# Criss-cross attention: V stored in two layouts, and transfers of eight rows

**Profile.** The page is one execution under the profiler, slowest core; times in us unless marked ns, Lnnn a source line. Parts: engine busy times, 40 slices in busy tenths (PEclk is TensorE's granted clock), DMA queues, the critical chain, the costliest instruction groups (busy, mean ns, idle before and its releaser), DMA issues.

```text
span 4016.8 us, 80516 instructions
## 1 busy us (share of the span) xinstructions
PE 3198.6 (80%) x26268; PEld 2108.6 (52%) x26268; DVE 2124.6 (53%) x3288; ACT 1267.3 (32%) x3106; POOL 2144.7 (53%) x2004
## 2 busy tenths in 40 slices
PE   0899977677699996866669999576767999876766
PEld 0344446666544444756644444475654444466665
DVE  8667688222366668622246766852224555693222
ACT  0233336222133334722203333462221333363222
POOL 0789830444488981044458988014446898503444
PEclk9999988666699997976669999797667999977666
DMA  9677720999967771299987776149997555307999
GB/s 364 222 234 236 234 90 27 341 342 343 357 211 229 240 229 43 93 340 347 350 313 225 241 228 214 34 142 350 348 345 245 153 160 152 109 24 270 358 353 341
DMA packets 892069, 951.64 MB, mean 237 GB/s; under 512 B 45920, under 2 KB 571232, under 8 KB 891232
## 3 DMA queue, kind: packets, MB, share of 16 engines
q1 hardware_dynamic: 552944, 680.64, 51.7%
q10 hardware_dynamic: 338928, 268.76, 19.9%
HBM read 678.71 MB, written 270.53 MB: 236 GB/s over the span
## 4 chain that ended last, share of the span: by engine, by line
PE 53%; DMA 24%; DVE 10%; issue 6%; ACT 3%; POOL 2%; SPq 2%; DVEq 0%; ACTq 0%; POOLq 0%
PE banks L451 49%; DMA region_w<-v_scratch 13%; DMA region_w<-x_dram 6%; POOL region_c L430 2%; DMA feed_tiles<-v_scratch 2%; DVE region_b L896 2%; DVE region_c L904 2%; DMA region_a<-x_dram 2%; DVE region_c L926 2%; PE banks L476 1%; DVE region_b L998 1%; SPq L382 1%; ACT region_c L713 1%; SPq L385 1%; ACT region_c L727 1%
## 5 line engine op out<-in xcount | busy, mean ns | idle before, releaser
L451 PE MATMUL banks<-region_w,region_b 128*128 128x512 f16 x6144 | 1408.8, 380 | 8.9 <-issue 8.9
L430 POOL TENSOR_TENSOR region_c<-region_c,region_w 128x512 f32<-128x512 f32 x368 | 464.6, 1263 | 1431.2 <-ACT region_c L727 1147.3
L1011 DVE SCALAR_TENSOR_TENSOR region_c<-banks,region_c 128x512 f32<-128x512 f32 x512 | 354.1, 692 | 1180.8 <-PE banks L451 705.8
L451 PEld LDWEIGHTS banks<-region_w,region_b 128*128 128x128 f16 x6144 | 596.4, 98 | 722.4 <-issue 45.4
L451 PE MATMUL banks<-region_b,region_w 128*128 128x128 f16 (+1 forms) x6144 | 674.8, 271 | 128.3 <-DMA region_w<-v_scratch 57.9
L451 PE MATMUL banks<-region_a,region_w 128*128 128x128 f16 x4416 | 494.4, 294 | 280.4 <-DMA region_w<-v_scratch 279.8
L451 PEld LDWEIGHTS banks<-region_b,region_w 128*128 128x128 f16 x6144 | 445.2, 104 | 330.7 <-issue 132.1
L451 PEld LDWEIGHTS banks<-region_a,region_w 128*128 128x128 f16 x4416 | 404.1, 135 | 369.9 <-DMA region_w<-v_scratch 291.5
L409 POOL TENSOR_SCALAR region_b<-region_b,vectors 128x512 f32<-128x512 f32 x496 | 561.4, 1143 | 25.6 <-POOL region_b L404 25.6
L866 DVE SCALAR_TENSOR_TENSOR region_b<-banks,region_b 128x512 f16<-128x512 f32 x512 | 352.3, 688 | 408.6 <-ACT region_b L658 404.7
L658 ACT ACTIVATE region_b<-banks 128x512 f16<-128x512 f32 x512 | 306.9, 599 | 824.1 <-PE banks L451 824.1
(11 more groups left out here) (109 smaller groups left out, 3774.3 us busy)
## 6 DMA issues: line engine op xcount, KB each, us to landing
region_b<-x_dram SPq DMA_DIRECT2D x224, 1024.0 KB, 6.8
region_w<-v_scratch SPq DMA_DIRECT2D x752, 256.0 KB, 4.8
v_scratch<-region_b ACTq DMA_DIRECT2D x128, 1024.0 KB, 9.1
out_dram<-region_c ACTq DMA_DIRECT2D x512, 256.0 KB, 5.2
region_w<-x_dram SPq DMA_DIRECT2D x368, 256.0 KB, 5.3
feed_tiles<-v_scratch SPq DMA_DIRECT2D x272, 256.0 KB, 5.1
feed_tiles<-x_dram SPq DMA_DIRECT2D x144, 256.0 KB, 5.3
region_a<-x_dram SPq DMA_DIRECT2D x16, 2048.0 KB, 15.3
```

Of the source, the lines that this page charges most:

```text
L430: nc.gpsimd.tensor_tensor(part, part, x_feed[t], ALU.add).then_inc(x_added, 1)
L451: last = pe.matmul(dst, left[a](k), right[c](k), start=(at == 0), stop=(at == len(passes) - 1))
L1011: nc.vector.scalar_tensor_tensor(out=part, in0=bank4[:, s].rearrange("p (r n) -> p r n", r=R), scalar=ATT_DOWN, in1=part, op0=ALU.mult, op ...
```

**Timings so far.**

| | before |
|---|---|
| time, median of three runs | 4020.07 us (4019.47 to 4029.04) |
| profiled execution: its time, its span | 4018.6 us, 4016.8 us |
| TensorE matmul busy | 3198.6 us (80%) |
| GpSimd busy | 2144.7 us (53%) |
| VectorE busy | 2124.6 us (53%) |
| ScalarE busy | 1267.3 us (32%) |
| DMA, mean over the span | 237 GB/s, 951.64 MB |
| chain that ended last | PE 53%, DMA 24%, DVE 10% |

**Reference program.**

```python
q = proj(Wq, bq); k = proj(Wk, bk); v = proj(Wv, bv)      # of _gn(x), 1x1 convolutions
e_row = jnp.einsum('bchw,bchi->bihw', q, k)
e_col = jnp.where(diag, -jnp.inf, jnp.einsum('bchw,bcjw->bjhw', q, k))
attn = jax.nn.softmax(jnp.concatenate([e_row, e_col], axis=1), axis=1)
a_row, a_col = (attn[:, :w], attn[:, w:])
out = jnp.einsum('bihw,bchi->bchw', a_row, v) + jnp.einsum('bjhw,bcjw->bchw', a_col, v)
return x + out
```

**Modification.** Attention's transfers (V, x and the output) take eight rows or columns, 512 KB, where they took four; six buffers take the place of seven. V is stored twice: `v_scratch` is read for the columns, and `v_rows_scratch`, in which the rows of one pixel column lie side by side, is read for the rows. In the projection one load brings x for two groups, in two halves by channel, and the statistics loads take eight rows of half the channels. Matmuls, evictions and additions keep their sizes.

```diff
-    FEED = 7
+    FEED = 6
+    FR = 8
+    V_PAD = 8
-        v_dram = nc.dram_tensor("v_scratch", [H, KC, W, 2 * P], F16).ap()
+        v_dram = nc.dram_tensor("v_scratch", [NG, KC, R, W, 2 * P], F16).ap()
+        v_rows_dram = nc.dram_tensor("v_rows_scratch", [KC, W, H + V_PAD, 2 * P], F16).ap()
...
-                sp.dma_start(stat_tile[s], x_pix[b + 1][:, :, bass.ds((i * NS + s) * PIX, PIX)]
+                sp.dma_start(stat_tile[s].rearrange("p k n -> p (k n)").rearrange("p (k n) -> p k n", k=KC // 2),
+                             x_pix[b + 1][:, s * KC // 2:(s + 1) * KC // 2, lanes_at(i * NS * PIX, NS * PIX)]
                              ).then_inc(stat_in[s], 16)
...
-                def x_load(i, s):
-                    sp.wait_ge(parts_ready[s], b * NI + i + 1)
-                    sp.dma_start(x_tile[s], x_pix[b][:, :, bass.ds((i * NS + s) * PIX, PIX)]).then_inc(x_in[s], 16)
+                def x_load(i, q):
+                    if not isinstance(i, int):
+                        for s in range(NS):
+                            sp.wait_ge(parts_ready[s], b * NI + i)
+                    for half in range(2):
+                        ks = slice(half * KC // 2, (half + 1) * KC // 2)
+                        at = 0 if isinstance(i, int) and i > 0 or not isinstance(i, int) else PIX
+                        sp.dma_start(x_pair[q][:, ks, at:NS * PIX],
+                                     x_pix[b][:, ks, lanes_at(i * NS * PIX + at, NS * PIX - at)]).then_inc(x_in[q], 16)
...
-                            chunk = v_dram[:, bass.ds(c, 1)].rearrange("h a w n -> h (a w) n")
-                            src = chunk.rearrange("h w n -> w h n") if d == 0 else chunk
-                            sp.dma_start(v_feed[t].rearrange("p r t c -> p r (t c)"), src[:, rows]
-                                         ).then_inc(feed_in[t], 16)
+                            if d == 0:
+                                src = v_rows_dram[bass.ds(c, 1), :, rows].rearrange("a w r n -> (a w) r n")
+                            else:
+                                src = v_dram[:, bass.ds(c, 1), :, rows].rearrange("g a r w n -> g (a r) (w n)")
+                            sp.dma_start(v_feed[t].rearrange("p r t c -> p (r t c)"), src).then_inc(feed_in[t], 16)
...
-                    act.dma_start(v_dram[lanes_at((i * NS + s) * R, R)].rearrange("r k w c -> w (r k) c"),
-                                  v_tile[s].rearrange("p r k t c -> p (r k) (t c)")).then_inc(v_stored[s], 16)
+                    rows = lanes_at((i * NS + s) * R, R)
+                    act.dma_start(v_rows_dram[:, :, rows].rearrange("k w r n -> w k (r n)"),
+                                  v_tile[s].rearrange("p k r t c -> p k (r t c)")).then_inc(v_stored[s], 16)
+                    act.dma_start(v_dram[lanes_at(i * NS + s, 1)].rearrange("g k r w c -> w (g k r) c"),
+                                  v_tile[s].rearrange("p k r t c -> p (k r) (t c)")).then_inc(v_stored[s], 16)
...
-                        act.dma_start(out_chunk[b][c][:, u * R:(u + 1) * R, :], acc[:, u * R:(u + 1) * R, :]
-                                      ).then_inc(acc_out[s], 16)
+                        act.dma_start(out_chunk[b][c][:, f * FR:(f + 1) * FR, :], acc[:, f * FR:(f + 1) * FR, :]
+                                      ).then_inc(acc_out[f % S], 16)
```

More of the change, by code:

```diff
@@ L86, in criss_cross_program @@
         bv_s, norm_scale, norm_bias = (vectors[:, 3 + j * KC:3 + (j + 1) * KC] for j in range(3))
-        feed_tiles = sb("feed_tiles", [P, 2 * PIX], F32)
+        feed_tiles = sb("feed_tiles", [P, 4 * FR * W], F32)
         small = sb("small", [P, 12, KC], F32)
@@ L104, in criss_cross_program @@
         b32 = region_b[:].bitcast(F32)
-        x_tile = [b32[:, s * KC * PIX:(s + 1) * KC * PIX].rearrange("p (k n) -> p k n", k=KC) for s in range(NS)]
+        x_pair = [t.rearrange("p (k n) -> p k n", k=KC) for t in (b32[:, 0:NS * KC * PIX], feed_tiles[:])]
         o = NS * XT
@@ L110, in criss_cross_program @@
         o += NS * XT
-        v_tile = [region_b[:, o + s * XT:o + (s + 1) * XT].rearrange("p (r k t c) -> p r k t c", r=R, k=KC, t=2)
+        v_tile = [region_b[:, o + s * XT:o + (s + 1) * XT].rearrange("p (k r t c) -> p k r t c", r=R, k=KC, t=2)
                   for s in range(NS)]
@@ L154, in criss_cross_program @@
         wqk_low = region_w[:, o + KC * P:o + 2 * KC * P].rearrange("p (k n) -> p k n", k=KC)
-        VT = R * 2 * P
-        IN_W = 5
-        assert IN_W * VT <= WLEN and IN_W + 2 == FEED and VT == 2 * PIX
+        VT = FR * 2 * P
+        IN_W = 2
+        assert IN_W * VT <= WLEN and IN_W + 4 == FEED
         feed = ([region_w[:, t * VT:(t + 1) * VT] for t in range(IN_W)] +
-                [feed_tiles[:, t * PIX:(t + 1) * PIX].bitcast(F16) for t in range(FEED - IN_W)])
-        v_feed = [t.rearrange("p (r t c) -> p r t c", r=R, t=2) for t in feed]
+                [feed_tiles[:, t * FR * W:(t + 1) * FR * W].bitcast(F16) for t in range(FEED - IN_W)])
+        v_feed = [t.rearrange("p (r t c) -> p r t c", r=FR, t=2) for t in feed]
         x_feed = [t.bitcast(F32) for t in feed]
@@ L176, in criss_cross_program @@
         w_in = sem("w_in")
-        x_in = [sem(f"x_in{s}") for s in range(NS)]
+        x_head = sem("x_head")
+        x_in = [sem(f"x_in{q}") for q in range(2)]
         stat_in = [sem(f"stat_in{s}") for s in range(NS)]
@@ L239, in criss_cross_program @@
         BANK_PROJ, BANK_SCORE, BANK_ATT = NG, NT, KC * 2 * NT
-        STORED = 16 * NT
-        FEEDS = [("v", 1, u) for u in range(NG)]
-        for u in range(NG):
+        PER = FR // R
+        NF = NG // PER
+        STORED = 16 * NF // S
+        FEEDS = [("v", 1, u) for u in range(NF)]
+        for u in range(NF):
             FEEDS += [("x", 0, u), ("v", 0, u)]
@@ L332, in image @@
             def image(b, more):
-                def x_load(i, s):
-                    sp.wait_ge(parts_ready[s], b * NI + i + 1)
-                    sp.dma_start(x_tile[s], x_pix[b][:, :, bass.ds((i * NS + s) * PIX, PIX)]).then_inc(x_in[s], 16)
-                x_load(0, 0)
+                def x_load(i, q):
[7 more added lines that the diff above has]
+                                     x_pix[b][:, ks, lanes_at(i * NS * PIX + at, NS * PIX - at)]).then_inc(x_in[q], 16)
+                for s in range(NS):
+                    sp.wait_ge(parts_ready[s], b * NI + 1)
+                stand(sp, "sp")
+                sp.dma_start(x_pair[0][:, :, 0:PIX], x_pix[b][:, :, 0:PIX]).then_inc(x_head, 16)
                 for s in range(S):
@@ L341, in image @@
                 sp.dma_start(region_w[:], w_dram).then_inc(w_in, 16)
-                x_load(0, 1)
+                x_load(0, 0)
+                x_load(1, 1)
                 if more:
[L344 to L351, removed]
+                    for s in range(NS):
+                        stat_load(b, 0, s)
+                with sp.Fori(1, NI // 2) as j:
+                    for q in range(2):
+                        x_load(j * 2 + q, q)
+                        if more:
+                            for s in range(NS):
+                                stat_load(b, j * 2 + q - 1, s)
                 if more:
-                    stat_load(b, NI - 1, 1)
+                    for s in range(NS):
+                        stat_load(b, NI - 1, s)
                 for d in (1, 0):
@@ L363, in image @@
                 for s in range(NS):
-                    sp.wait_ge(v_stored[s], 16 * NI * (b + 1) + 16)
+                    sp.wait_ge(v_stored[s], 32 * NI * (b + 1) + 32)
                 stand(sp, "sp")
@@ L373, in image @@
                         kind0, d0, u0 = FEEDS[at - FEED] if not ago else FEEDS[t + (FEED_USES[t] - 1) * FEED]
+                        last0 = u0 * PER + PER - 1
                         if kind0 == "v":
-                            sp.wait_ge(att_done[u0 % S], step_done(m - ago, d0, u0))
+                            sp.wait_ge(att_done[last0 % S], step_done(m - ago, d0, last0))
                         else:
-                            sp.wait_ge(x_added, (m - ago + 1) * NG + u0 + 1)
-                        rows = slice(u * R, (u + 1) * R)
+                            sp.wait_ge(x_added, (m - ago + 1) * NG + last0 + 1)
+                        rows = slice(u * FR, (u + 1) * FR)
                         if kind == "v":
-                            chunk = v_dram[:, bass.ds(c, 1)].rearrange("h a w n -> h (a w) n")
-                            src = chunk.rearrange("h w n -> w h n") if d == 0 else chunk
-                            sp.dma_start(v_feed[t].rearrange("p r t c -> p r (t c)"), src[:, rows]
-                                         ).then_inc(feed_in[t], 16)
+                            if d == 0:
[3 more added lines that the diff above has]
+                            sp.dma_start(v_feed[t].rearrange("p r t c -> p (r t c)"), src).then_inc(feed_in[t], 16)
                         else:
```

(73 more changed lines are left out.)

**After the run.** The kernel now needs 3.7% less time.

The changed kernel takes 3873.98 us (median of four runs, 3870.56 to 3877.74) against 4023.18 us before in the same series: a ratio of 0.9628, 95% interval 0.9611 to 0.9645. The profiled spans are 3874.0 and 4016.8 us, 142.8 us apart.

What follows compares the result with a forecast made beforehand. The prediction took the DMA engines to bound attention and TensorE the projection: 4020 us, less 155 from larger pieces in attention, plus 10 for waits in the projection, gives 3875 us, range 3800 to 3950.

Steps and rivals of the forecast that it cites:

- The DMA engines are the limit in attention, and the time goes by the pieces: Attention: DMA share 1.01 at 348 GB/s, bytes not removed, so larger pieces of 4 KB give the gain, 155 us.
- 4 KB pieces run at 410 GB/s, of which two thirds are kept: Attention: at the statistics loads' 410 GB/s a chunk takes 82 us; about two thirds of that gain kept, 88 us.
- The column phase and the seam will at times wait for TensorE: Attention's column phase and chunk seam: sometimes waiting for TensorE rather than data, one reason for taking only two thirds.
- The second store costs 10 us in the projection: Projection: a second store of 2.6 to 3.5 us a group fits with some waits, 3 us an image, about 10 us.
- The slower case: Projection: doubled store holds each group of three at 16 us (250 us), attention gives back only 130: 4140 us; slower 0.05.
- 88 us a chunk for the 96 that it starts from: Attention: a chunk's 33.6 MB take 96 us at 348 GB/s, 16 times in the run; forecast 88 us after.
- the bound of 230 us: Attention: most that faster pieces could gain, 14 us a chunk, from 96 us at 348 GB/s to 82 at 410.

**Why the time was right and the reason only in part.**

**The main cause.** The kernel gained 149 us (4023.18 to 3873.98). The largest single part comes from attention's feed, which now holds 3 MB in buffers where it held 1.8 MB, so that more loads are under way while V and x are being used. With twelve buffers of 256 KB for seven, V stored once and read in the old pieces of 512 B and 2 KB, the kernel took 3909.28 us against 4020.88, 111.6 us less. The second copy of V, which makes the pieces of V by rows 2 KB, brought this to 3875.74 us. The two overlap: the second copy is worth 53 us with seven small buffers (3966.53 us), 34 us beside twelve, and 61 us beside the six large ones of the changed kernel (3934.66 us with one copy). Units of eight and pieces of 4 KB saved no more than twelve small buffers with 2 KB: 3873.98 against 3875.74 us.

**"The DMA engines are the limit in attention, and the time goes by the pieces": this step failed outside the middle of the row phase.** A chunk of attention is a column phase and a row phase, with a seam between two chunks. The prediction read a DMA share of 1.01 at 348 GB/s over four chunks as full engines, so that only faster pieces could help. In the middle of a row phase that holds: pieces of 512 B and 2 KB moved 382 GB/s with seven buffers and 383 with twelve, pieces of 2 KB throughout 399 and 406, pieces of 4 KB 420. Elsewhere there was room: with the old pieces and twelve buffers for seven, the seam moved 406 GB/s for 271, the first 15 us of the row phase 367 for 340 and its last 5 us 393 for 222, and the whole chunk ran at a share of 1.05 and 367 GB/s for 1.00 and 346. There the buffers were the limit: in the row phase before, the sync engine waited 23.8 of 66.7 us for TensorE and GpSimd to give one back, and with twelve 2.8 of 61.2 us. The opposite run shows it as well: pieces of 4 KB with four buffers of 512 KB took 4153.94 us, the row phase at 342 GB/s, TensorE waiting 31.7 of its 69.8 us for V. The prediction named the buffers nowhere in its sum and put all 155 us down to the pieces. An estimate of what faster pieces give in the changed kernel: the 46.7 us that the middle took at 382 GB/s would be 42.5 at 420, so 4.2 of the 8.8 us that a chunk gained.

The Trainium skill, in "Perfetto Trace Analysis", section "Identifying the Most-Contended Engine", says that occupancy misleads for DMA, because there are 16 engines, and asks for the utilization of the memory bandwidth, from the bytes moved, instead. This trace agrees: in the middle of the row phase a share of 1.09 stood for 382 GB/s and one of 1.03 for 420. The same page of the Trainium skill, under "Optimization Strategy", says that the same gap repeating on an engine that should be saturated can mean "there isn't enough SBUF/PSUM for the next tile to be allocated (buffer count, tile sizes)". This trace agrees: more buffers were worth 111.6 us.

**"4 KB pieces run at 410 GB/s, of which two thirds are kept": right in size, wrong in what it was put down to.** A chunk was put at 88 us, and the second chunk of the first image lasts 88.2. The middle of its row phase runs at 420 GB/s, but the row phase as a whole at 403, and 2 KB pieces ran at 406 with twelve buffers and 4 KB ones at 342 with four. "Perfetto Trace Analysis" of the Trainium skill, section "DMA Optimizations", recommends going from 2 to 4 or 8 KB as a large gain. In this kernel the measurement decides otherwise where enough is asked for ahead (406 to 420 GB/s in the middle, 3875.74 us with 2 KB, 3873.98 with 4 KB). What the 4 KB pieces gain there is offset at the start: the first 15 us of the row phase move 354 GB/s in the changed kernel and 405 with twelve small buffers. With the six large buffers the piece did count: each transfer in two halves of 2 KB took 3922.33 us. Why six buffers filled by halves are 47 us slower than twelve small ones is not settled; the middle of the row phase moved 405 GB/s there too, and the seam and the column phase took 7.2 and 23.4 us for 5.8 and 22.0.

**"The column phase and the seam will at times wait for TensorE": the wait is another one.** The column phase is held by ScalarE, which evicts for 21.14 of its 22.10 us, and the DMA share falls to 0.82 in it. The seam grew from 4.4 to 6.9 us: the first eviction of a chunk overwrites the sums of the one ahead, and has to wait until these are stored. ScalarE waits for that store for 5.8 us of the seam after, and 3.2 before.

**"The second store costs 10 us in the projection": nothing was paid.** TensorE stays busy 432 us of the first image's 442 with a DMA share of 0.86, and with one copy it is busy for 431.6 of 442.0 us. That the transfers of a group fit beside TensorE's work was right; the waits allowed for did not come. The slower case, a projection held by its stores at 16 us a group, did not appear; its own terms, two loads of 3.35 us and stores of 3.47 and 3.5, add up to 13.7 us and not to 16.

**The sum.** Its terms do not follow from each other: 88 us a chunk for the 96 that it starts from is 128 us in sixteen, while two thirds of the bound of 230 us are 153, or 86.4 us a chunk. The chunk took 97.0 us before, and so attention gave about 141 us (16 chunks of 8.8) where 155 were forecast; the 10 us of the projection were not charged. The two misses nearly cancel, and that is why 3875 us stood so close to 3873.98: luck. The time alone would have confirmed a reason that holds in part only.

**What to carry to other kernels.**

When a stage is fed through a ring of buffers, count what can be under way: all buffers less those in use, times their size. A DMA share of 1.0 does not show that this is enough; give the ring more buffers first, in the transfers that are there, and look whether GB/s rise. Read the rate in the middle of a phase apart from its ends: here the middle went by the size of the pieces (382, 406, 420 GB/s), the ends by the buffers. Making transfers larger at the same memory leaves fewer buffers, and each is held longer: with four of 512 KB, 2 MB, the kernel took 134 us more than the old one with seven of 256 KB.

**What the runs showed of the hardware.**

The DMA share goes over 1: 1.08 in a row phase with 512 B and 2 KB pieces at 380 GB/s, while 4 KB pieces at 403 GB/s show 1.01. Pieces of 512 B for a third of the bytes cost little with twelve buffers: 61.2 us of row phase for 59.2 with 2 KB ones, and 383 GB/s for 406 in its middle.

Where 3 MB of loads, V by rows in 512 B pieces among them, can be queued, issuing itself slows. Issues of x on the sync engine's queue (min/median/max ns), before and with one copy and twelve buffers:

```profile
L385 SPq DMA_DIRECT2D region_w<-x_dram x368: 332/333/1392, 721.7 to 4004.8; - x184
```

```profile
L403 SPq DMA_DIRECT2D feed_tiles<-x_dram x352: 332/948/2547, 714.9 to 3890.2; - x176
```

With one copy and six buffers of 512 KB the median is 1460 ns; with twelve buffers and two copies it is 333 ns. In a row phase with one copy and twelve buffers the queue waited only 2.8 us for TensorE and GpSimd together, and for 23.8 us before the change (21.2 and 2.6): the wait had moved from the buffers to the issue, which makes up 17% of that run's chain that ended last, for 2% before.

TensorE's granted clock in the row phase was 0.57 before and 0.78 after, means between its two levels, 0.50 (1.2 GHz) and 1.00 (2.4 GHz); its matmuls took 31.8 us for 43.6. It did not wait less: 27.4 us for V in 15 waits after, 22.8 us in 31 waits before, with eight rows of work between two waits where there were four. Which of these raises the clock is not settled. The shorter row phase does not go by the clock: it took the same 59.2 us at 0.78 after and at 0.70 with two copies and twelve buffers of 256 KB, and at the same 0.64 it took 63.7 us with two copies and seven buffers and 61.2 with one copy and twelve.
